# Plain f32 chunks in place of high and low parts in a two-layer interaction kernel, with gathers, sums and copies moved between engines

### Which function is being tuned?

```python
e = jnp.stack([tbl_0[ids[:, 0]], ..., tbl_38[ids[:, 38]]], axis=1)   # (2048, 39, 16)
def _cin_layer(h, h0, W, b):
    z = jnp.einsum('bhd,bmd->bhmd', h, h0)
    z = z.reshape(z.shape[0], -1, z.shape[-1])
    y = jnp.einsum('oc,bcd->bod', W, z) + b[None, :, None]
    return jax.nn.relu(y)
y0 = _cin_layer(e, e, W0, b0)                      # W0: (128, 39 * 39)
next_hidden, direct0 = y0[:, :64, :], y0[:, 64:, :]
direct1 = _cin_layer(next_hidden, e, W1, b1)       # W1: (128, 64 * 39)
z = jnp.sum(jnp.concatenate([direct0, direct1], axis=1), axis=-1)
h = jnp.concatenate([z, dense_ctx], axis=1)        # (2048, 208)
h = jnp.maximum(h @ W_top1 + b_top1, 0.0)          # 512
h = jnp.maximum(h @ W_top2 + b_top2, 0.0)          # 256
y = h @ W_top3
```

### What was edited?

All chunks become plain f32: the products of VectorE go from one ring z of 8 steps straight to TensorE, two records a chunk, and the high and low parts of products and weights, with the rings zh, zl and zp, are gone. TensorE follows VectorE's program position by 2 steps instead of 6. The rotations of all slots 1 to 19 are double buffered and come by DMA from tile 2 on for layer 0 and tile 1 on for layer 1; tile 0 has none, and its operands, with those of tile 1's layer 0, are replicated by TensorE into PSUM. GpSimd only gathers, the first 20 gathers at once and each later one behind a product; the rests and the sums over the dimensions go to VectorE. The bases are prepared three tiles ahead, at the positions of PREPARE. ScalarE issues the copies of the features to DRAM and the loads of the top network's weights; SyncE issues the rotations.

```diff
-IN_SBUF = 8
-SB_SLOTS = 2 * IN_SBUF
-PSUM_TILES = 2
-EARLY = C0 + 1
-RUNS = [(lo, min(hi, SB_SLOTS)) for lo, hi in ((1, 4), (4, 7), (7, 8), (8, 11), (11, 13), (13, 16), (16, 18))
-        if lo < SB_SLOTS]
-assert EARLY <= SB_SLOTS < C1
-FIRST_ORDER = [(1, i) for i in range(2)] + [(0, 0), (0, 1), (0, 2), (0, 3)] + [(1, i) for i in range(2, S1)]
+RUNS = [(1, 4), (4, 7), (7, 10), (10, 13), (13, 16), (16, 19), (19, 20)]
+FIRST_ORDER = [(1, i) for i in range(4)] + [(0, i) for i in range(S0)] + [(1, i) for i in range(4, S1)]
 ORDER = [(0, 0), (0, 1), (1, 0), (1, 1), (0, 2), (0, 3)] + [(1, i) for i in range(2, S1)]
 LAST_ORDER = [(1, i) for i in range(S1)]
-PLAIN1 = [[1,4,6,8]]*4+[[1,6,8]]*2+[[1,6],[]]
-PLAIN0 = [[0, 1, 2, 3]] + [[]] * (NT - 1)
...
+NZ, NREP, NEP, LAG = 8, 3, 3, 2
+PREPARE = {1: ((0, 0), (0, 1), (0, 2), (0, LAG + 1)), 2: ((0, 8), (0, 9), (0, 10), (0, 10)),
+           3: ((1, 4), (1, 5), (1, 6), (1, 5)), 4: ((2, 0), (2, 1), (2, 2), (1, 11))}
+PREPARE.update({k: ((k - 3, 10), (k - 3, 11), (k - 3, 12), (k - 3, 8)) for k in range(5, NT)})
+AT_ONCE, AT_LAYER0 = 2 * PER_GROUP, 2
+SUM_AT = 9
...
+def in_psum(t, layer):
+    return t == 0 or (t == 1 and layer == 0)
+def prepared_in(t, p, what):
+    return [k for k, at in PREPARE.items() if at[what] == (t, p)]
 
...
-        rots = [sb(f"rots{k}", [128, 1 + EARLY, COLS], f32) for k in range(2)]
-        late_rots = sb("late_rots", [128, SB_SLOTS - EARLY, COLS], f32)
+        rots = [sb(f"rots{k}", [128, 1 + C1, COLS], f32) for k in range(2)]
         y2 = sb("y2", [128, 2, COLS], f32)
         z = sb("z", [128, NZ, 2, COLS], f32)
-        zh = sb("zh", [128, NZH, 2, COLS], f32r)
-        zl = sb("zl", [128, NZH, 2, COLS], f32r)
-        zp = sb("zp", [128, NZP, 2, COLS], f32)
...
-            sp.dma_start(w0q, w0_b).then_inc(w0_in, 16)
-            sp.dma_start(w1s, w1_split).then_inc(w1_in, 16)
+            sp.dma_start(w0q[:, :, :], w0_b).then_inc(w0_in, 16)
             for tile, src in ((bias0[:, :], b0), (bias1[:, :], b1)):
                 sp.dma_start(tile, src).then_inc(biases_in, 16)
-            sp.dma_start(w1p[:, :, :], w1_plain).then_inc(plain_in, 16)
-            sp.wait_ge(zeroed, 1)
...
+            sp.dma_start(w1s[:, :, :], w1_all).then_inc(w1_in, 16)
+            def rotations(t):
                 for j, (lo, hi) in enumerate(RUNS):
-                    if (lo < EARLY) != early:
-                        continue
-                    before = t - (2 if early else 1)
-                    if before >= 0:
-                        sp.wait_ge(z_made, number[(before, 1, (hi - 1) // 2)] + 1)
+                    if t >= 3:
+                        sp.wait_ge(z_made, number[(t - 2, 1, (hi - 1) // 2)] + 1)
                     src = bass.AP(tensor=copies.tensor, offset=(t * COPIES * F + first_copy_row(lo)) * COLS,
                                   ap=[[COLS, 128], [6 * COLS, hi - lo], [1, COLS]])
                     sp.dma_start(rot(t, lo, hi), src).then_inc(rots_in(t, j)[0], 16)
 
-            for t in range(NT):
-                copy_features(t)
-                rotations(t, True)
-                if t == 0:
-                    rotations(0, False)
-                elif t >= 2:
-                    rotations(t - 1, False)
-            rotations(NT - 1, False)
+            for t in range(1, NT):
+                sp.wait_ge(copied[t % 2], 2 * 16 * nth(t))
+                rotations(t)
...
-            def lookup(t, j):
-                pool.indirect_dma_start(rows[:, t, j * D:(j + 1) * D], None, tables,
...
             pool.wait_ge(idx_made, 1)
-            for t in range(GATHERS_AHEAD):
+            for t in range(NT):
                 for j in range(PER_GROUP):
-                    lookup(t, j)
-            n = S0
...
+                    at = t * PER_GROUP + j
+                    if at >= AT_ONCE:
+                        pool.wait_ge(z_made, S0 + max(0, at - AT_ONCE - AT_LAYER0 + 1))
+                    pool.indirect_dma_start(rows[:, t, j * D:(j + 1) * D], None, tables,
+                                            bass.IndirectOffsetOnAxis(ap=idx[:, at:at + 1], axis=0))\
+                        .then_inc(gathered[t], 16)
...
-                if n in split_rank:
-                    made, value = low_done(n)
-                    pe.wait_ge(made, value)
-                else:
-                    pe.wait_ge(z_made, n + 1)
-                r = 128 if layer else K0
-                high, low = (w1h, w1l) if layer else (w0h, w0l)
+                pe.wait_ge(z_made, n + 1)
                 for c, s in enumerate(chunks(layer, i)):
-                    start, stop = first_step and c == 0, final and c == len(chunks(layer, i)) - 1
-                    if n not in split_rank:
...
+                    r = (H1 if s == HALF_SLOT else 128) if layer else K0
+                    weights = w1s[0:r, s, :] if layer else w0s[0:r, s, :]
+                    last = nc.tensor.matmul(accs[layer], weights, z[0:r, n % NZ, c, :], start=first_step and c == 0,
+                                            stop=final and c == len(chunks(layer, i)) - 1)
                 last.then_inc(w_done, 1)
...
-            replicate_base(1)
-            pe.wait_ge(w_low, 2)
-            pe.wait_ge(half_made, 2)
-            pe.wait_ge(plain_in, 16)
-            n = done = S0
+            pe.wait_ge(w1_in, 16)
+            n = S0
             for t in range(NT):
                 for p, (layer, i) in enumerate(steps_of(t)):
-                    if in_psum(t + 1 - layer, layer, i):
+                    if in_psum(t + 1 - layer, layer):
                         replicate(n)
-                    if done <= n - lag_at(t, p):
-                        products(done)
-                        done += 1
+                    if n - LAG >= S0:
+                        products(n - LAG)
                     n += 1
-                    if t + 2 < NT and p == PREPARE[t][P_BASE]:
-                        replicate_base(t + 2)
+                    for k in prepared_in(t, p, 3):
+                        replicate_base(k)
...
-            def high_part(n):
-                k, (_, layer, i) = split_rank[n], order[n]
-                w, r = len(chunks(layer, i)), 128 if layer else K0
-                act.wait_ge(z_made, n + 1)
-                if k >= NZH:
-                    act.wait_ge(w_done, split_steps[k - NZH] + 1)
-                nc.scalar.activation(zh[0:r, k % NZH, 0:w, :], z[0:r, k % NZ, 0:w, :], ACT.Copy).then_inc(zh_made, 1)
...
-                    act.wait_ge(copied[t % 2], 2 * 16 * (t // 2))
                     act.wait_ge(z_made, number[(t - 2, 1, 0)] + 1)
+                if t >= 3:
+                    act.wait_ge(copied[t % 2], 2 * 16 * nth(t - 2))
                 nc.scalar.activation(rots[t % 2][:, 0:2, :], slot(("base", t)), ACT.Copy).then_inc(base_made, 1)
+            def copy_features(t):
+                base = rots[t % 2][:, 1, :]
+                act.wait_ge(base_made, t + 1)
+                act.dma_start(copies[t, 0:K0, :], base[0:K0, :]).then_inc(copied[t % 2], 16)
+                act.dma_start(copies[t, K0:COPIES * F, :], base[0:COPIES * F - K0, :]).then_inc(copied[t % 2], 16)
 
...
-            act.wait_ge(w0_sum, 1)
-            nc.scalar.activation(w0h[:, :, :], w0s[:, :, :], ACT.Copy).then_inc(w_high, 1)
...
             prepare(0)
             base_out(0)
+            for tile, src in ((dense[:, :], dense_t), (top1a[:, :], wt1[H1:H1 + L1, :]),
+                              (top1b[H1:128, :], wt1[0:H1, :]), (top1b[0:DENSE, :], wt1[H1 + L1:, :]),
+                              (biast1[:, :], bt1), (top2[:, :, :], wt2.rearrange("(k p) n -> p k n", p=128)),
+                              (biast2[:, :], bt2), (top3[:, :], wt3)):
+                act.dma_start(tile, src).then_inc(mlp_in, 16)
+            act.wait_ge(biases_in, 16 * BIASES)
+            layer0_out(0)
             prepare(1)
-            layer0_out(0)
             base_out(1)
-            n = S0
-            for t in range(NT):
...
+            copy_features(1)
+            layer0_out(1)
+            prepare(2)
+            base_out(2)
+            copy_features(2)
+            layer1_out(0)
+            prepare(3)
+            base_out(3)
+            copy_features(3)
+            layer0_out(2)
+            prepare(4)
+            base_out(4)
+            copy_features(4)
+            layer1_out(1)
+            for t in range(2, NT):
+                if t + 3 < NT:
+                    prepare(t + 3)
+                if t == MLP_T:
+                    dense_in(0)
+                    mlp_out(0, 0)
+                if t + 1 < NT:
+                    layer0_out(t + 1)
+                if t + 3 < NT:
+                    base_out(t + 3)
+                    copy_features(t + 3)
+                if t == MLP_T:
+                    mlp_out(0, 1)
+                    mlp_out(0, 2)
+                if t == NT - 1:
+                    dense_in(1)
+                layer1_out(t)
...
+                if n >= NZ:
```

(149 more changed lines are left out.)

144 lines of the change are left out of this document (14 added, 130 removed).

### Where does the old version spend its time?

The page is one execution under the profiler, slowest core; times in us unless marked ns, Lnnn a source line. Parts: engine busy times, 40 slices in busy tenths (PEclk is TensorE's granted clock), DMA queues, the critical chain, the costliest instruction groups (busy, mean ns, idle before and its releaser), DMA issues.

```text
span 300.6 us, 2387 instructions; the slowest of 8 cores (290.2 to 300.6 us)
## 1 busy us (share of the span) xinstructions
PE 214.9 (71%) x719; PEld 129.3 (43%) x719; DVE 243.4 (81%) x218; ACT 130.9 (44%) x169; POOL 182.4 (61%) x124
## 2 busy tenths in 40 slices
PE   0007530388998698869687969996699999569875
PEld 0003200155654454434353535543455776237654
DVE  3246110899999999999999999999699999699920
ACT  1142001554645174517452725471647663654312
POOL 4887773068678988898889781009800299309500
PEclk9999955587999889999999986999799999957995
DMA  6862792175871591059016900293018506200000
GB/s 146 265 162 60 186 307 49 53 246 60 261 269 5 163 381 42 6 187 382 17 6 221 360 4 0 72 392 112 1 56 315 209 0 203 78 0 0 0 0 0
DMA packets 23160, 39.66 MB, mean 132 GB/s; under 512 B 3571, under 2 KB 5380, under 8 KB 23020
## 3 DMA queue, kind: packets, MB, share of 16 engines
q1 hardware_dynamic: 20156, 38.42, 37.7%
q0 software_dynamic: 2560, 0.66, 4.4%
q10 hardware_dynamic: 432, 0.43, 0.6%
HBM read 36.31 MB, written 3.20 MB: 131 GB/s over the span
## 4 chain that ended last, share of the span: by engine, by line
DVE 33%; issue 22%; POOL 16%; PE 16%; DMA 7%; ACT 5%; another core or an unknown queue 1%; DVEq 0%; SPq 0%; ACTq 0%; POOLq 0%
DVE zl L348 17%; DVE z L757 12%; POOL rows L407 7%; POOL sums L419 6%; PE ps L506 3%; DMA rots<-copies 3%; POOL rest L336 3%; PE ps L508 3%; PE ps L507 3%; PE ps L497 3%; DMA rows<-tables,idx 2%; DMA copies<-rots 2%; DVE zp L757 2%; PE ps L547 1%; ACT rots L623 1%
## 5 line engine op out<-in xcount | busy, mean ns | idle before, releaser
L600 ACT ACTIVATE zh<-z 128x1024 fp32r<-128x1024 f32 (+2 forms) x84 | 85.6, 1022 | 96.5 <-DVE z L757 95.6
L407 POOL DMA_INDIRECT rows<-tables,idx x80 | 105.8, 1322 | 23.3 <-issue 18.8
L348 DVE TENSOR_TENSOR zl<-z,zh 128x1024 fp32r<-128x1024 f32 (+2 forms) x84 | 104.6, 1247 | 3.1 <-ACT zh L600 3.1
L506 PE MATMUL ps<-zh,w1l 128*128 128x512 f32 x104 | 51.4, 494 | 27.1 <-DVE zl L348 20.9
L419 POOL TENSOR_TENSOR sums<-relus 128x512 f32<-128x512 f32 x7 | 34.2, 4880 | 33.0 <-ACT relus L642 33.0
L497 PE MATMUL ps<-zp,w1p 128*128 128x512 f32 x96 | 47.1, 615 | 0.0
L508 PE MATMUL ps<-zh,w1h 128*128 128x512 f32 x104 | 44.0, 423 | 0.0
L507 PE MATMUL ps<-zl,w1h 128*128 128x512 f32 x104 | 43.8, 422 | 0.0
L506 PEld LDWEIGHTS ps<-zh,w1l 128*128 128x128 f32 x104 | 20.9, 201 | 52.3 <-DVE zl L348 34.6
L757 DVE TENSOR_TENSOR z<-rots,y 128x1024 f32<-128x1024 f32 x25 | 30.2, 1207 | 15.2 <-ACT y L632 15.2
L336 POOL TENSOR_TENSOR rest<-rows,parts 128x160 f32<-128x160 f32 x6 | 13.9, 2317 | 40.4 <-ACT parts L614 40.4
(11 more groups left out here) (60 smaller groups left out, 209.4 us busy)
## 6 DMA issues: line engine op xcount, KB each, us to landing
rots<-copies SPq DMA_DIRECT2D x16, 768.0 KB, 4.4
late_rots<-copies SPq DMA_DIRECT2D x16, 768.0 KB
late_rots<-copies SPq DMA_DIRECT2D x8, 512.0 KB
rots<-copies SPq DMA_DIRECT2D x8, 256.0 KB
copies<-rots SPq DMA_DIRECT2D x8, 234.0 KB
z<-w_split SPq DMA_DIRECT2D x1, 1280.0 KB
rows<-tables,idx POOLq DMA_INDIRECT x80
copies<-rots SPq DMA_DIRECT2D x8, 156.0 KB
```

Source lines behind the costliest of these rows:

```text
L348: eng.tensor_tensor(zl[0:r, k % NZH, 0:w, :], z[0:r, k % NZ, 0:w, :], zh[0:r, k % NZH, 0:w, :].bitcast(f32), ALU.subtract).then_inc(low_do ...
L407: pool.indirect_dma_start(rows[:, t, j * D:(j + 1) * D], None, tables, bass.IndirectOffsetOnAxis(ap=idx[:, t * PER_GROUP + j:t * PER_GROUP ...
L506: nc.tensor.matmul(acc, low[0:r, at, :], zh[0:r, k, c, :], start=start, stop=False)
L600: nc.scalar.activation(zh[0:r, k % NZH, 0:w, :], z[0:r, k % NZ, 0:w, :], ACT.Copy).then_inc(zh_made, 1)
```

### What were the times without the change?

| what | value |
|---|---|
| median of 3 runs (lowest to highest) | 304.29 us (302.3 to 307.13) |
| the profiled execution's own time | 302.4 us |
| span in the profile, slowest core (core 1) | 300.6 us |
| spans of cores 0 to 3 | 290.2, 300.6, 292.7, 300.4 us |
| spans of cores 4 to 7 | 290.7, 292.1, 290.8, 293.5 us |
| mean granted TensorE clock, median of cores 0 to 3, of cores 4 to 7 | 0.907, 0.793 |
| busy PE / DVE / ACT / POOL | 214.9 / 243.4 / 130.9 / 182.4 us |
| of DVE: low parts (L348), 84 records | 104.6 us |
| of PE: records of plain layer 1 chunks (L497), 96 | 47.1 us, mean 615 ns |
| of PE: records of one pass of three (L508), 104 | 44.0 us, mean 423 ns |
| DMA queue of the copies and rotations | 38.42 MB, 37.7% of 16 engines' span |

### What did the forecast say?

The prediction took TensorE to replace VectorE as the bound: 37 us start, 236 us TensorE work at clock 0.81, 5 us waiting, 11 us tail and 2 us outside the span make 291, stated as 289 us, range 266 to 309.

### Did it help?

Change in run time: -4.5%.

| what | before | after |
|---|---|---|
| median (lowest to highest) | 303.59 us (302.3 to 307.13) | 290.11 us (287.68 to 290.56) |
| the profiled execution's own time | 302.4 us | 290.47 us |
| spans of cores 0 to 3 | 290.2, 300.6, 292.7, 300.4 us | 288.3, 286.5, 285.4, 288.7 us |
| spans of cores 4 to 7 | 290.7, 292.1, 290.8, 293.5 us | 277.4, 283.2, 280.4, 277.6 us |
| busy PE / DVE / ACT / POOL of the slowest core | 214.9 / 243.4 / 130.9 / 182.4 us | 226.7 / 157.5 / 44.6 / 93.6 us |

The ratio is 0.9553 (95% interval 0.9475 to 0.9632): 4.5% faster. First the page: the slices of 7.2 us, and three groups.

The account below looks back on a forecast made before the run.

Parts of the forecast that it names:

- its mechanism: Steady stretch: dropping the low parts leaves VectorE about 20 us a tile, so TensorE becomes the bound.
- the middle term: TensorE work after tile 0's layer 0: 219 us for 209 chunks, 11 us replications, about 6 us small network; 236 us.
- 5 us for all waiting: Allowance of 5 us for tile 2's rotations coming late, since its base is made only at step 10 of iteration one.
- The step that failed in the sum: the clock: TensorE's plain chunks were priced at 1.05 us each, as on a core whose granted clock was 0.81.
- the 191 us: The same TensorE work on core 1, at clock 1.00, instead of 236 us at 0.81.
- Its rival, a clock of 0.74 under denser work: Denser TensorE work lowers the clock to about 0.74: matmuls 258 us, whole 313 us; slower by over 2% had chance 0.15.
- the slowest core, expected on the die with the lower clock: The slowest core sets the time and was expected on the die with the lower clock, 0.81.
- The start: Up to the first layer 1 matmul, placed at 37 us, because ScalarE's write of y at 51.35 would come earlier.
- ScalarE's preparation of tile 1: First reason for the shorter start: tile 1's preparation moves behind the write of y.
- The other reason, tile 0's rotations: Second reason for the shorter start: tile 0's rotations, which filled the DMA engines before y, are no longer sent.
- The tail: From the last product to the span's end, 289.46 to 300.6 before; predicted to stay 11 us.

### Why the prediction's time was right and two of its terms were not

The prediction said 289 us, from 37 us of start, 236 us of TensorE work at a granted clock of 0.81, 5 us of waiting, 11 us of tail and 2 us outside the span. The measured median is 290.11 us. The direction was right, and so was its mechanism, TensorE in VectorE's place as the bound, from 145 us on; from 58 to 145 us neither was the bound. The time was right by luck: two errors in the middle term cancelled.

**The main cause of the gain: the low parts leave VectorE.** Before, VectorE was busy 30.00 of 30 us in the steady stretch, 104.6 of its 243.4 us on low parts. The kernel before with plain chunks alone, everything else as it was, took 273.06 us against 302.91 beside it. (ScalarE's high parts went with the low ones; ScalarE had been busy only 14.52 of 30 us, and on the core with 0.81 a chunk cost TensorE 1.05 us as plain f32 against three passes of 0.26, so it is VectorE's relief that pays.) That is 30 us of gain, where the whole change gives 13.5. TensorE becomes the bound, as predicted: in the changed kernel it is busy 30.00 of 30 us from 200 to 230 us, with VectorE at 22.33.

**What gives some 17 us back: the rows of tiles 2 to 5 are asked for too late, and their bases are placed too early.** A base is a tile's gathered rows, spread by TensorE over the partitions. With one gather behind each product and only 20 ahead, the last gather of tile 4 was issued at 107.62 us, its rows came at 116.24, and TensorE stood 11.88 us before the base made of them. The waits before bases were 6.1, 6.2, 11.9 and 1.9 us for tiles 2 to 5; with two of 0.2 they add up to 26.4 us on core 3, and TensorE was busy 59.08 of the 87 us from 58 to 145. The prediction had 5 us for all waiting, for tile 2's rotations, and did not set the step at which the gate lets a tile's last gather go beside the step that needs it. With three gathers behind every two products, and nothing else changed, the kernel took 275.22 us and the waits before bases were 11.5 us. With no gate at all they were still 12.9 us on a core of the half of the chip that bore it. By the difference some 14 of the 26.4 us were late rows; the rest was TensorE's program reaching a base before VectorE's program had transposed its parts. With TensorE's base replications placed later as well it took 273.01 us, and those waits were zero on its slowest core. The later places alone gave 283.93 us. So the pace of the gathers gave back the larger part, the place of the bases the smaller, and they overlap.

**The step that failed in the sum: the clock.** The prediction priced 209 chunks at 1.05 us each, the pace of plain chunks on a core whose granted clock was 0.81 in the one trace of the kernel before. After the change two chunks took 1.72 us, 0.86 each, and the clock was 1.00 on all eight cores from 170 to 230 us. The 0.81 belonged to four cores in one execution: in the 21 later executions of the kernel before, every core's mean clock was between 0.88 and 0.93. VectorE bounded that kernel, so a lower clock hardly showed in its spans, and the spans gave no warning that the die was not at its usual clock. The 236 us should have been the 191 us that the prediction names for a clock of 1.00. Its rival, a clock of 0.74 under denser work, shows in no run: where TensorE was densest the clock was 1.00. No die had the 0.81 now; the slowest core, expected on the die with the lower clock, was on the one whose start came late. A low clock can still come back: in one of six executions with plain chunks alone, cores 4 and 5 had means of 0.84 and 0.83, and it took 289.37 us where the others took 270.06 to 273.68.

The Trainium skill, "TensorE: Matmul & The Clock Gate", section "Seeing it yourself", says that a peak-current limiter takes a die to 13/16 of the clock once three of its cores run dense matmuls, and that sustained dense work on all cores should be budgeted at 1.95 GHz. The 0.81 of the first trace is that value; but on this kernel's steady stretch, with TensorE busy 29.6 to 30.0 of 30 us on every core in both stretches of 30 us from 170 to 230 us, the trace shows 1.00, so here the measurement decides against the budget.

**How the errors cancelled.** The first layer 1 matmul of core 3 started at 39.25 us and its last product ended near 276.8 us, so the stretch lasted 237.6 us, against 236 + 5 predicted. It holds some 208 us of busy TensorE (206.7 up to 275 us) instead of 191, since the clock's mean was 0.82 from 58 to 145 us, where TensorE stood idle again and again and then ran for a time at the lower of its two levels, 1.2 GHz. The rest is the wait of 26.4 us before bases, 1.9 us for tile 2's rotations and 0.8 us for a relu of ScalarE. A wrong clock stood in for waits that had not been seen.

**The start.** Predicted 37 us, measured 39.25 on the slowest core and 32.9 to 34.4 on cores 4 to 7. The size was right, and of the two reasons given one holds. ScalarE's preparation of tile 1 moved behind the write of y: that is borne out. In the kernel before, core 0 (and five more alike) wrote y right behind that preparation, which had stood 12.34 us for tile 1's rows:

```profile
37.43 0.47 ACT L614 ACTIVATE parts<-rows 128x160 bf16<-128x160 f32 x1 [12.34 <-DMA rows<-tables,idx]
...
39.35 1.37 ACT L632 ACTIVATE y<-ps,bias 64x512 f32<-64x512 f32 x2
```

In the changed kernel cores 4 to 7 wrote it at 30.2 to 31.7 us. The other reason, tile 0's rotations, is not borne out. The 51.35 us blamed on them was one core's; the other seven had 38.0 to 41.8. The changed kernel sends no such rotations, yet y came at 34.7 to 36.6 us on cores 0 to 3, though layer 0 was done by 32 us. There GpSimd issues 22 gathers without a pause (the 20 at once, and two whose gate is open by then), the last at 30.90. With ten more at once y came at 44.2 to 49.9 us on one half of the chip and stayed at 30.4 to 32.1 on the other. So the unbroken run of gathers holds y back, and longer for a longer one; it is not tied to the end of the run, for with all 80 at once y came at 50.1 to 59.1 us, while the last gather was issued at 100.48. Whether the rotations took any part in the kernel before was not tried.

**The tail.** Predicted 11 us; from about 276.8 to the span's end at 288.7 it was 12 us.

**What stays open.** Plain chunks alone took 273.06 us and the changed kernel with both mends (the faster pace and the later bases) 273.01, so the rest of the change brought nothing in sum. Two parts of it cancel: on core 1 the first layer 1 matmul came at 39.90 us instead of 58.21, but TensorE was then busy 71.99 us instead of 85.85 from 58 to 145 us. What the double-buffered rotations, ScalarE's copies and the rests on VectorE each do was not tried, so a kernel with the early start and without the holes stays open. Why one half of the chip is held up by a run of gathers was not found.

### What carries over to other kernels?

When a kernel bounded by one engine is to become bounded by another, price the new bound at every clock that the cores of the trace show, and do not take one die in one execution for the rule: the old bound hides it. When work is tied behind counted steps, write down for each tile the step that releases its last piece and the step that needs its result, in each engine's program; for tiles 2 to 5 they were one product apart, less than the 3 to 7 us between the end of the last gather's issue and the first use of its rows. And before such a tie is taken away as a mere cost, try how the other engines bear the burst: without it this kernel took 339.72 us.

### What did the runs show of the hardware?

- A run of indirect DMAs without a pause, issued by GpSimd, held up the other engines of four cores and not those of the other four. With 80 in a row core 1's TensorE was busy 20.29 of 76 us at 7 GB/s of DMA traffic, and core 5's 61.59. The four cores were 4 to 7 in the two runs on one chip and 0 to 3 in the others. One gather behind each product, or three behind two, did not do it.
- Plain f32 work kept TensorE busy 30.00 of 30 us at a granted clock of 1.00 on all eight cores from 200 to 230 us. A chunk of 128 by 512 took 0.86 us as plain f32; on the core that had 0.81 it took 1.05 us, and the three f32r passes of a chunk started 0.26 us apart.
